# Row sums of a masked attention by a product with ones, and the last layer's second sequence in two halves

## What was changed

The row sums of the exponential are no longer accumulated by ScalarE: TensorE multiplies the transposed exponential with one column of ones into PSUM, ahead of the attention product, and VectorE takes the reciprocal of that. The last layer's product, sum and store of sequence 1 are done in two halves of 128 columns. A semaphore of an early step is merged with another (`x_gate`). The diff, without the hunk of the semaphores' names:

```diff
--- before.py
+++ after.py
...
@@ -195,7 +195,6 @@
         m_hide = sb("m_hide_sb", [P, T, P])
         m_low = sb("m_low_sb", [P, T])
         m_bq = sb("m_bq_sb", [P, DC, P])
-        m_sum = sb("m_sum", [P, T])
         m_inv = sb("m_inv_sb", [P, T])
 
 
@@ -325,6 +324,10 @@
 
         def own(t):
             return 4 * t
+
+        def f_sum(t, n):
+
+            return PS[:, (3, 1)[n], 0:P] if t else PS[:, 2, 0:D]
 
         S_BANK = (1, 2, 7)
         PT_BANK = (5, 6)
@@ -391,10 +394,13 @@
             load(l_gk1[:, :, :], "l_gk1", "ld_gla")
             load(l_gk2[:, :], "l_gk2", "ld_gla")
             load(l_wo[:, :, :], "l_wo", "ld_gla")
-            for t in range(T):
-                sp.wait_ge(S["x_done"], nth(L_F, t))
-                sp.dma_start(out[:, t], X[:, t]).then_inc(S["stored"], DMA)
-            sp.wait_ge(S["stored"], T * DMA)
+            sp.wait_ge(S["x_done"], nth(L_F, 0))
+            sp.dma_start(out[:, 0], X[:, 0]).then_inc(S["stored"], DMA)
+            for n in range(2):
+                cs = slice(n * P, (n + 1) * P)
+                sp.wait_ge(S["x_done"], nth(L_F, 1) + n)
+                sp.dma_start(out[:, 1, cs], X[:, 1, cs]).then_inc(S["stored"], DMA)
+            sp.wait_ge(S["stored"], 3 * DMA)
 
         def key_decay(engine, t):
 
@@ -899,8 +905,7 @@
 
             def m_exp(t):
                 act.wait_ge(S["m_low"], t + 1)
-                act.activation(m_e[t], m_s[t], ACT.Exp, bias=m_low[:, t:t + 1], scale=-1.0,
-                               accum_out=m_sum[:, t:t + 1]).then_inc(S["m_exp"], 1)
+                act.activation(m_e[t], m_s[t], ACT.Exp, bias=m_low[:, t:t + 1], scale=-1.0).then_inc(S["m_exp"], 1)
 
             def m_turned(t):
                 act.wait_ge(S["m_pT_ps"], t + 1)
@@ -1432,13 +1437,17 @@
             def m_attend(t):
                 pe.wait_ge(S["m_v"], 1)
                 pe.wait_ge(S["m_pT"], t + 1)
+                pe.matmul(PS[:, 2 + t, P:P + 1], m_pT[t], ones[:, 0:1], start=True, stop=True)\
+                    .then_inc(S["m_sum_ps"], 1)
                 pe.matmul(PS[:, 6 + t, D:2 * D], m_pT[t], m_v[:, t, :], start=True, stop=True).then_inc(S["m_o_ps"], 1)
 
 
             def f_out(t):
                 pe.wait_ge(S["w_step"], 5)
                 pe.wait_ge(S["ln_T"], nth(L_F, t))
-                product(PS[:, 2 + t, 0:D], lambda c: xnT[:, c, t, :], lambda c: f_w[:, c, :]).then_inc(S["f_out_ps"], 1)
+                for n in range(t + 1):
+                    cs = slice(n * P, (n + 1) * P) if t else slice(0, D)
+                    product(f_sum(t, n), lambda c: xnT[:, c, t, :], lambda c: f_w[:, c, cs]).then_inc(S["f_out_ps"], 1)
 
             m_bias()
             m_fold()
@@ -1585,10 +1594,10 @@
             def x_gate():
 
                 dv.wait_ge(S["x_sig"], 1)
-                dv.tensor_scalar(col("x_sm"), col("x_sm"), 1.0, None, ALU.add).then_inc(S["x_sigmoid"], 1)
-                dv.wait_ge(S["x_sigmoid"], 1)
-                dv.reciprocal(col("x_sm"), col("x_sm")).then_inc(S["x_sigmoid"], 1)
-                dv.wait_ge(S["x_sigmoid"], 2)
+                dv.tensor_scalar(col("x_sm"), col("x_sm"), 1.0, None, ALU.add).then_inc(S["x_sig"], 1)
+                dv.wait_ge(S["x_sig"], 2)
+                dv.reciprocal(col("x_sm"), col("x_sm")).then_inc(S["x_sig"], 1)
+                dv.wait_ge(S["x_sig"], 3)
                 dv.tensor_scalar(row("x_bo"), row("x_bo"), 2.0, col("x_sm"), ALU.mult, ALU.mult)\
                     .then_inc(S["x_bias"], 1)
 
@@ -1959,8 +1968,8 @@
                 dv.tensor_reduce(m_low[:, t:t + 1], m_s[t], AX, ALU.min).then_inc(S["m_low"], 1)
 
             def m_norm(t):
-                dv.wait_ge(S["m_exp"], t + 1)
-                dv.reciprocal(m_inv[:, t:t + 1], m_sum[:, t:t + 1]).then_inc(S["m_inv"], 1)
+                dv.wait_ge(S["m_sum_ps"], t + 1)
+                dv.reciprocal(m_inv[:, t:t + 1], PS[:, 2 + t, P:P + 1]).then_inc(S["m_inv"], 1)
 
             def m_add(t):
                 dv.wait_ge(S["biased"], 2 * T + t + 1)
@@ -1975,9 +1984,11 @@
                 i = nth(L_F, t) - 1
                 dv.wait_ge(S["ln_rstd"], i + 1)
                 dv.wait_ge(S["biased"], 3 * T + t + 1)
-                dv.wait_ge(S["f_out_ps"], t + 1)
-                dv.scalar_tensor_tensor(out=X[:, t], in0=PS[:, 2 + t, 0:D], scalar=ln_rs[:, i:i + 1], in1=X[:, t],
-                                        op0=ALU.mult, op1=ALU.add).then_inc(S["x_done"], 1)
+                for n in range(t + 1):
+                    cs = slice(n * P, (n + 1) * P) if t else slice(0, D)
+                    dv.wait_ge(S["f_out_ps"], t + n + 1)
+                    dv.scalar_tensor_tensor(out=X[:, t, cs], in0=f_sum(t, n), scalar=ln_rs[:, i:i + 1], in1=X[:, t, cs],
+                                            op0=ALU.mult, op1=ALU.add).then_inc(S["x_done"], 1)
 
             ln_apply(L_G,0)
             ln_stats(L_G,1)
```

More of the change, by code:

```diff
@@ L73 @@
 a_q_ps a_k_ps a_v_ps a_qT a_kh a_v a_s_ps a_top a_low a_shift a_exp a_pT_ps a_pT a_o_ps a_inv a_ctx a_cT_ps a_cT a_out_ps
-x_k_ps x_k x_v_ps x_v x_vl_ps x_vl x_sig x_sigmoid  x_bias
+x_k_ps x_k x_v_ps x_v x_vl_ps x_vl x_sig x_bias
 x_q_ps x_q km x_s_ps x_sum x_sum_low x_max x_max_low x_shift x_shift_low x_exp x_exp_low x_pT_ps x_pT x_o_ps x_inv x_part x_ctx0 x_ctx1 x_cT_ps x_cT x_out_ps
@@ L80 @@
 g_qx g_kx g_a_ps g_at g_o_ps g_sq g_ss_ps g_ve g_rr g_wo g_y g_out_ps g_acc0 g_acc1 g_pair atz
-m_k_ps m_k m_hide m_kq_ps m_kq m_kb_ps m_v_ps m_v m_s_ps m_s m_low m_exp m_pT_ps m_pT m_o_ps m_inv
+m_k_ps m_k m_hide m_kq_ps m_kq m_kb_ps m_v_ps m_v m_s_ps m_s m_low m_exp m_pT_ps m_pT m_o_ps m_inv m_sum_ps
 f_out_ps
```

## What the kernel has to compute

```python
def _L1_xattn_ref(query, input_flatten, input_padding_mask, Wq, bq, Wk, bk, Wo, bo):
    ...
    scores = jnp.einsum('nhqd,nhkd->nhqk', Q, K)
    scores = jnp.where(input_padding_mask[:, None, None, :], -jnp.inf, scores)
    attn = jax.nn.softmax(scores, axis=-1)
    V = jnp.broadcast_to(input_flatten[:, None], (n, N_HEADS, len_in, D_MODEL))
    out = jnp.einsum('nhql,nhld->nhqd', attn, V)
    out = out.transpose(0, 2, 1, 3).reshape(n, len_q, D_MODEL)
    return out @ Wo.T + bo

def _L1_ffn_ref(input, weight, alpha, bias):
    ...
    w_ternary = ternary_quantize(weight)
    w_eff = w_ternary * alpha
    out = jnp.einsum('bsd,od->bso', input, w_eff) + bias
    return out

...
x = x + _L1_xattn_ref(_layernorm(x, axis=-1), ctx_1024, mask_BxS2_bk0, ...)
x = x + _L1_ffn_ref(_layernorm(x, axis=-1), L1_ffn_weight, L1_ffn_alpha, L1_ffn_bias)
```

## The kernel as it stood

| what | before |
|---|---|
| time, median of 3 (lowest to highest) | 170.1 us (169.53 to 171.54) |
| time of the profiled execution | 169.65 us |
| its span, slowest core (all cores) | 167.8 us (166.9 to 167.8) |
| busy share of the span: TensorE, VectorE, ScalarE, GpSimd | 95%, 67%, 56%, 49% |
| TensorE busy from 160 to 166 us | 1.36 + 1.59 + 1.50 = 4.45 us |
| granted clock of TensorE, 156 to 166 us | 1.00 of full speed |
| last VectorE sum, start and duration | 165.20 us, 0.48 us |
| stores of the output: number, size, median from issue to landing | 2, 128 KB each, 1.7 us |

### One profiled run, no edit

The page is one execution under the profiler, slowest core; times in us unless marked ns, Lnnn a source line. Parts: engine busy times, 40 slices in busy tenths (PEclk is TensorE's granted clock), DMA queues, the critical chain, the costliest instruction groups (busy, mean ns, idle before and its releaser), DMA issues.

```text
span 167.8 us, 3363 instructions; the slowest of 8 cores (166.9 to 167.8 us)
## 1 busy us (share of the span) xinstructions
PE 158.9 (95%) x1128; PEld 140.0 (83%) x1128; DVE 112.7 (67%) x349; ACT 94.1 (56%) x243; POOL 82.8 (49%) x120
## 2 busy tenths in 40 slices
PE   7997999999999999979999999999998999999783
PEld 7986898885867999769998999999995859898553
DVE  4438372847776955543996788888776579757581
ACT  3104597247789956159764677777432559162320
POOL 5307400685267642319874899999802022025441
PEclk9999999999999999999999999999999999999999
DMA  4999999999600483000000000000000000000001
GB/s 126 206 282 304 345 329 367 275 350 339 246 29 4 139 263 120 0 0 0 0 4 2 0 4 0 0 0 4 2 0 0 2 4 0 0 0 0 4 0 63
DMA packets 4240, 15.99 MB, mean 95 GB/s; under 512 B 992, under 2 KB 1408, under 8 KB 3200
## 3 DMA queue, kind: packets, MB, share of 16 engines
q1 hardware_dynamic: 4224, 15.79, 29.4%
HBM read 15.52 MB, written 0.26 MB: 94 GB/s over the span
## 4 chain that ended last, share of the span: by engine, by line
PE 72%; DMA 7%; DVE 7%; ACT 5%; POOL 3%; issue 3%; SPq 2%; DVEq 0%; ACTq 0%; POOLq 0%
PE PS L1262 19%; PE PS L949 15%; DMA on_chip_cols<-cols 7%; PE PS L1290 6%; PE PS L1139 5%; PE PS L1020 4%; PE PS L1277 4%; PE PS L1119 3%; PE PS L1097 3%; PE PS L1009 2%; PE PS L963 2%; PE PS L1369 2%; PE PS L1378 1%; ACT on_chip_work L649 1%; ACT on_chip_xnT L588 1%
## 5 line engine op out<-in xcount | busy, mean ns | idle before, releaser
L1262 PE MATMUL PS<-on_chip_halves 128*128 128x256 f32 x258 | 35.3, 287 | 0.0
L1262 PEld LDWEIGHTS PS<-on_chip_halves 128*128 128x128 f32 x258 | 32.7, 192 | 0.6 <-issue 0.3
L495 POOL TENSOR_TENSOR on_chip_halves<-on_chip_e_gu,on_chip_halves 128x512 fp32r<-128x512 f32 x16 | 22.0, 1375 | 4.9 <-ACT on_chip_halves L690 3.8
L415 POOL TENSOR_TENSOR on_chip_ln_rs<-on_chip_ln_varsb,on_chip_mhalf 128x1 f32<-128x1 f32 x12 | 6.7, 557 | 25.6 <-DVE on_chip_ln_varsb L1500 24.5
L588 ACT ACTIVATE on_chip_xnT<-PS 128x256 f32<-128x256 f32 x12 | 4.6, 384 | 21.1 <-PE PS L963 18.0
L1809 DVE SCALAR_TENSOR_TENSOR on_chip_X<-PS,on_chip_comb_sb,on_chip_X 128x256 f32<-128x256 f32 x34 | 15.0, 477 | 0.5 <-PE PS L1277 0.2
L1797 DVE TENSOR_TENSOR on_chip_work<-PS,on_chip_work 128x256 f32<-128x256 f32 (+1 forms) x22 | 9.3, 422 | 8.0 <-ACT on_chip_work L790 7.9
L1290 PE MATMUL PS<-on_chip_halves 128*128 128x256 f32 x90 | 13.1, 283 | 0.0
L790 ACT ACTIVATE on_chip_work<-PS 128x256 f32<-128x256 f32 (+1 forms) x22 | 8.4, 383 | 7.9 <-PE PS L1262 6.3
L1290 PEld LDWEIGHTS PS<-on_chip_halves 128*128 128x128 f32 x90 | 11.8, 192 | 0.0
L495 POOL TENSOR_TENSOR on_chip_halves<-on_chip_s_gu,on_chip_halves 128x512 fp32r<-128x512 f32 (+1 forms) x6 | 7.6, 1288 | 7.7 <-ACT on_chip_halves L690 7.7
(11 more groups left out here) (214 smaller groups left out, 383.9 us busy)
## 6 DMA issues: line engine op xcount, KB each, us to landing
on_chip_e_gu<-e_gu SPq DMA_DIRECT2D x4, 1024.0 KB, 24.5
on_chip_e_dn<-e_dn SPq DMA_DIRECT2D x4, 512.0 KB, 27.1
on_chip_s_gu<-s_gu SPq DMA_DIRECT2D x1, 1408.0 KB, 16.0
on_chip_xw<-xw SPq DMA_DIRECT2D x1, 1024.0 KB, 11.5
on_chip_mw<-mw SPq DMA_DIRECT2D x1, 1024.0 KB, 14.5
on_chip_late<-l_vg SPq DMA_DIRECT2D x1, 1024.0 KB, 8.2
on_chip_s_dn<-s_dn SPq DMA_DIRECT2D x1, 768.0 KB, 18.9
on_chip_rows<-rows SPq DMA_DIRECT2D x1, 640.0 KB, 12.5
```

The lines of the kernel that those rows point to most:

```text
L495: gp.tensor_tensor(half_of(wgu_low[b % NW], b), gate_up_of(b), half_of(wgu_high[b % NW].bitcast(F32), b), ALU.subtract).then_inc(S["w_low" ...
L1262: m = pe.matmul(ps, half_of(w[b % NW], b)[:, g, c, :], x[:, c, :, :].rearrange("p t k -> p (t k)"), start=(i == 0), stop=(i == len(steps) ...
```

## Measured

Slower: a run takes 1.5% more time than it did.

The changed kernel is slower: ratio of its time to that of the kernel before 1.0153, 95% interval 1.0113 to 1.0192. Its runs took 171.38 to 172.92 us, those of before 169.53 to 171.54 us, and the profiled execution 172.69 us.

What follows compares the result with a forecast made beforehand. No engine is full in the last ten microseconds; one chain through TensorE, ScalarE and VectorE, in program order, sets the time. Order adds 0.9 us, the end (+0.24, -0.13, -0.1) nothing: 170.1 + 0.9 = 171.0 us, range 170.0 to 172.0 us.

Steps and rivals of the forecast that it cites:

- the order of VectorE's program: VectorE, last stage: sequence 0's reciprocal waits for its product, so sequence 1's scores and the last product come 0.9 us later.
- TensorE's clock: TensorE, 160 to 166 us: longer gaps halve the clock, 4.45 us of products double, 175.4 us; slower by over 1%: 18%.
- the last store: End of the kernel: half of 128 KB, which had landed in 1.7 us, estimated at -0.1 us.
- the slack behind it: Before the last product: 0.1 us of slack, after which sequence 1's delay still reaches that product as +0.9 us.
- The product with ones: TensorE, ahead of the attention product: takes the row sum's place, about 0.2 us each.
- The halves' products: TensorE, last layer, sequence 1: two halves of about 0.68 us each where the whole took 1.12 us, +0.24 us.
- The last sum at half width: VectorE, at the end: the half's sum takes some 0.35 us against 0.48 us, -0.13 us.

## Afterwards

### Why the prediction was wrong

The forecast was 171.0 us, 0.9 us slower, in a range of 170.0 to 172.0 us; the measured ratio is 1.0153, some 2.6 us on 169.8 us, and the median of its four runs is 172.7 us. The main cause is the order of VectorE's program. The forecast named it first, but it had a second price. VectorE worked in program order: it stood idle 2.06 us for the reciprocal of sequence 0, which now waits for a product on TensorE, and took sequence 1's scores only behind it, at 159.32 us. With that reciprocal alone moved behind the scores the ratio fell from 1.0153 to 1.0044. The remaining 0.4% is of the size of what the halves of the last layer cost by themselves: alone on the kernel before they gave 1.0046. Two steps of the forecast failed: the sum had no term for TensorE's clock, and it had the last store shorter, where the kernel's end came 1 us later.

- **The delay by VectorE's order**, forecast as 0.9 us at the last product (that of sequence 1 in the last layer), was right within 0.1 us: from the last sum ahead of the masked attention to the last product it took 9.90 instead of 9.10 us, 0.80 us more, on the cores that kept TensorE's clock. Sequence 1's attention product came 1.05 us later, so the slack behind it was 0.25 us and not the 0.1 us of the forecast. The product with ones, forecast as 0.2 us ahead of the attention product, was right too: the attention product starts 0.21 us behind it, and with the order mended the way to the last product is 9.32 us, 0.22 us longer than before.
- **The clock is the first step that failed.** The longer gaps on TensorE were named as the strongest way to clearly slower, at 175.4 us, and the sum had no term for them. Before, core 0 had recorded a clock of 0.50 only from 167.61 us on, behind TensorE's end at 165.50 us. The gap ahead of sequence 1's transpose grew from 0.15 to 0.77 us on every core, and 1.0 to 2.7 us after that transpose began, five of eight cores went to a granted clock of 0.50; there the last layer's product of sequence 0 took up to 2.05 us instead of 1.10 us and the last product started 0.9 to 1.3 us later again. The kernel's time is that of its slowest core, so one core that loses the clock is enough. With three idle products in the gap the clock stayed at 1.00 in this stretch on all cores and the ratio fell to 1.0105, though the delay was untouched. The price was smaller than the 4.4 us forecast for it, which doubled all of TensorE's busy time from 160 to 166 us: 1.4 of those 4.45 us are products that nobody reads. Even where the clock was 0.50 all the way from 161 to 167 us, on one core with the row sums changed alone, the last product started only 2.0 us later. Over the profiled executions, 10 of the 24 cores with the gap of 0.77 us had a clock of 0.50 between 159 and 167 us while TensorE still worked, and none of the 48 with a gap of 0.16 us or less.
- **The halves' products** were forecast as twice 0.68 us against 1.12 us, +0.24 us. They took 1.13 us together: four passes by themselves take 0.68 us, but the second four added only 0.45 us to the first. The last sum at half width was right, 0.35 against 0.48 us. From the last product's start to the last sum's end it is 1.52 against 1.72 us, so the halves won 0.20 us there, where +0.11 us was forecast.
- **The last store is the second step that failed.** It was forecast as 0.1 us shorter. The end of the kernel behind the last sum was 1 us longer instead: 3.09 to 3.30 against 2.13 to 2.24 us. VectorE's code is one instruction longer in the changed kernel, by the second half's sum (350 against 349 on the page); in the kernel before, one more VectorE instruction moved a fetch of 8 KB of its code from 3.2 to 3.5 us behind the last sum to 1.3 to 1.5 us, and a single whole store was not held up by it (ratio 1.0007). With two half stores, 8 packets of the second one, a sixteenth of it, ran only after that fetch, on every core. With both half stores kept and the fetch moved away the end was 2.09 to 2.18 us. It took both, the fetch at that place and the second half store: with the halves alone one core had the fetch start 1.52 us behind the last sum, and 8 packets came behind it; with the whole store and the longer code one had it start at 1.53 us, and none did.

The sum by core shows that these are the parts. Core 0, at full clock: +0.80 for the order, -0.20 for the halves, 3.17 - 2.13 = +1.04 us for the end, together +1.64 us. Core 4: 10.96 - 9.10 = +1.86 us for order and clock, -0.02 us for product and sum (a part of it at half clock), 3.30 - 2.13 = +1.17 us for the end, together +3.0 us. The spans of the slowest cores differ by 171.0 - 167.8 = 3.2 us; the rest is when the stage began.

The same lengths give an estimate for a kernel that no run has, with the reciprocal behind the scores and the fetch moved away: 9.33 + 1.52 + 2.13 = 12.98 us, against 9.10 + 1.72 + 2.17 = 12.99 us before. By this estimate the row sums by a product win nothing even with their order mended, and what the halves win pays for them.

What stays open is which cores lose the clock. All eight do the same work with the same gap, and in the three profiled runs with this gap five, two and three of them lost it. Open, too, is how the fetch holds up the 8 packets: on core 4 of the changed kernel the rest of the store had run by 169.03 us and the fetch was recorded only from 169.24 us, and yet the 8 packets came behind it.

### What to carry to other kernels

When an instruction is given a later producer, move it down in its engine's program, behind everything that doesn't need it: the instructions queued behind it are the cost, not the instruction. Here that one move took the ratio from 1.0153 to 1.0044. When a change opens a gap on TensorE, as here from 0.15 to 0.77 us, put a lower clock into the sum as a term, read from rows at either level (here 1.10 us for the last layer's product at 1.00, and up to 2.05 us at 0.50), and try a few idle products in the gap: here three brought it to 0.10 us, and the clock stayed at 1.00 from 160 to 166 us. At the very end of a kernel look at the instruction queue among the last stores. Here the halves alone, with a fetch 1.14 to 1.52 us behind the last sum, ended 2.96 to 3.61 us behind that sum, and with the fetch moved away 2.09 to 2.18 us; a timing of a store at the end means little before that is known.

### What the runs showed of the hardware that wasn't expected

One instruction more in VectorE's code moved its 8 KB fetch from 3.2 to 3.5 us behind the last sum, which is behind the end of the span, to 1.3 to 1.5 us, and twelve more moved it from 1.14 to 1.52 us behind that sum to 4.5 to 4.8 us ahead of it. Where two half stores ended the kernel with the fetch there (five kernels, all eight cores), the fetch took 0.3 to 1.6 us, and 8 packets, one sixteenth of the second half store, ran only behind it. What decides when a fetch starts, no run shows beyond these shifts. With the halves alone the end behind the last sum was 2.96 to 3.61 us, and 2.09 to 2.18 us with the fetch moved away.

Four instructions more in SyncE's code, put into the changed kernel, moved nothing: the fetch still started 1.15 to 1.21 us behind the last sum. In the kernel with the halves alone the two stores of 64 KB landed in 1.6 us at the median without the fetch, against 1.7 us for one of 128 KB before: half the size took 0.1 us less.
